# The next tile's gate matmuls between the last projection and the layer-norm statistics

## Chip, cores and metric

One Trainium2 chip, all 8 cores (NeuronCores), one program. Each core does its own part and none waits for another. The metric is device time in microseconds (us) of the slowest core, from one launch. Engines are named TensorE (PE), VectorE (DVE), ScalarE (ACT), GpSimd (POOL) and SyncE (SP); matmul results go to PSUM banks, everything else lies in SBUF.

## The reference

Input: 16384 tokens of 1024 channels. One block of linear attention, a layer norm, a mixture of 8 experts with 2 chosen per token, another layer norm.

```python
xx = shift(x, 1)                                   # the token before
k, v, r = ((x * m + xx * (1 - m)) @ W.T for m, W in ((mk, Wk), (mv, Wv), (mr, Wr)))
state = k * v + exp(time_decay) * state            # a scan over the tokens, per channel
o = r * (time_first * (k * v) + state)
out = ((o - mean(o)) / sqrt(var(o) + eps) * g + b) @ Wo.T
x1 = layernorm(x + out)
scores = sigmoid(x1 @ gate.T)                      # 8 experts, the 2 best are taken
y = sum over the 2 chosen e: (relu((x1 * score_e) @ up_e.T) ** 2) @ down_e.T
result = layernorm(x1 + y)
```

## The kernel before

Each core takes 2048 tokens, in four tiles of 512 (t = 1 to 4), with a tile 0 ahead that only warms the scan's state. Channels lie on the partitions in 8 blocks (`KC`). After the four tiles comes the expert stage (from L444 on TensorE), with gathered tokens and streamed weights; the change doesn't touch it.

The program is one written list per engine, with semaphores between them. Each engine runs its list in order, so the place of a call in a list is its place in time. For one tile TensorE's list (L417 to L430) is:

- `attention(t)`: for each of the 8 channel blocks `mc` three projections, k, v and r, of 8 matmuls 128x512 each (L253). The k and v operands are the mixes of x and its shifted copy. The first r projection waits for the last mix of the tile, `v_mix(t, 23)` (L364). The second block waits, in tiles 3 and 4, for DVE's copy of the gate's result, `v_xg` (L380).
- in tile 1 only, the two small folds `mean` and `bias` (L306), the second of which waits for the last product of O.
- `stats(t)`: 64 small matmuls (L393, L396) that sum O, O times a folded gate matrix, and O squared per token. It waits for O's last block (`v_o`, DVE L546) and for the last square (`a_osq`, ScalarE L1104).
- `out_proj(t)`: 64 matmuls 128x512 (L410) in four blocks of 128 tokens, each block followed by DVE's residual sum `zed` (L645). Blocks 2 and 3 wait for the sums of blocks 0 and 1, whose PSUM banks they take. In tile 1 it also waits for the scaled Wo (DVE L584).
- `x_gate(t + 1)`: the routing logits of the raw input of the next tile, 32 matmuls of 128x8 in float32 (L267), each two records in the profile (64 in all). It waits for the next tile's x (`d_x`), for ScalarE's copy of k in tile 1 (bank 1), and at t + 1 = 4 for a table (bank 6). `x_gate(1)` stands alone, between `attention(0)` and `attention(1)` (L416).

DVE, in the same tile: per channel block `chain` (L520) makes k times v (L526, from v in PSUM and ScalarE's copy of k), the scan (L531), the weighted sum (L539) and O (L546). From block 6 on it also makes the next tile's mixes (L516). After the last block come `norm0` (L603, waits for the statistics), the four residual sums with their norms (L645 to L668), the routing, and the rest of the mixes of tile t + 1, up to number 23. `norm0b` (L613) waits for ScalarE's square root. Then the next tile starts: DVE copies the gate's result in tile 2 ahead of the first block, in tiles 3 and 4 behind it (`x_gate`, L596).

ScalarE copies k (L1098), squares O (L1104), scales x for the mixes (L1133, at most four ahead of DVE), takes roots, normalises (L1150), and at the tile's end computes the scores (L1110), ahead of the next tile's first copy of k. The first residual sum (L645) needs the output projection's first block, the root, and GpSimd's addition of x and a constant (L1280). SyncE loads the x of tile t + 2 when the last mix of tile t + 1 and `p_xg(t + 1)`, the gate's end, are there (`x_free`, L1442).

Of the kernel before, what the change touches and what calls it, by code (L numbers as in the profile page):

```python
# [88 lines left out]
def view(t, first, *dims, partitions=128):  # L89

    return bass.AP(t, first, [[t.shape[1], partitions], *[list(d) for d in dims]])
# [16 lines left out]
def build_once(known):  # L108
# [17 lines left out]
    with st:  # L126
# [33 lines left out]
        def c(name, a=0, b=None):  # L160
            lo, hi = CST[name]
            return CONST[:, lo + a:(hi if b is None else lo + b)]
# [75 lines left out]
        def up(name, *event):  # L238
            return sg[name].up(*event)

        def at(name, *event):
            return sg[name].sem, sg[name].at(*event)
# [3 lines left out]
        LAST = NT - 1  # L246
# [3 lines left out]
        def _(eng):  # L250
# [6 lines left out]
            def x_gate(t):  # L257

                eng.wait_ge(sem["d_x"], 16 * t)
                bank = 1 if t == 2 else 6  # L260
                if t == 2:
                    eng.wait_ge(*at("a_k", 1, KC - 1))
                if t > 3:
                    eng.wait_ge(*at("v_tok", t - 3))
                for j in range(4):
                    for k in range(KC):
                        ins = T_.matmul(P[bank][:, j * 8:(j + 1) * 8], XT[:, k, 1 + j * 128:129 + j * 128],  # L267
                                        c("gate", k * 8, k * 8 + 8),
                                        start=(k == 0), stop=(k == KC - 1))
                ins.then_inc(*up("p_xg", t))  # L270

            def fold(step):

                if step == "n":
                    eng.wait_ge(sem["d_wn"], 16)
                    eng.wait_ge(*at("v_set", "gate"))
                    eng.wait_ge(*at("v_xg", 1))
                    for kc in range(KC):
                        for mc in range(KC):
                            ins = T_.matmul(P[6][:, kc * 16:kc * 16 + 16], WNT[:, mc, kc * 128:kc * 128 + 128],  # L280
                                            GATEB[:, mc * 16:mc * 16 + 16],
                                            start=(mc == 0), stop=(mc == KC - 1))
                if step in (0, 1):
                    if step == 0:
                        eng.wait_ge(sem["d_wo"], 16)
                    else:
                        eng.wait_ge(*at("v_fold", "sum"))
                    for kc in range(KC):
                        ins = T_.matmul(P[7 - step][0:2, :], view(CONST, CST["g"][0] + kc, [8, 2]),  # L289
                                        WOS[:, kc, step * 512:step * 512 + 512],  # L290
                                        start=(kc == 0), stop=(kc == KC - 1))
                if step == "e":
                    eng.wait_ge(*at("v_fold", "nb"))
                    eng.wait_ge(*at("v_set", "ones"))
                    eng.wait_ge(*at("a_sums", 0))
                    T_.matmul(P[7][:, 0:128], ONES, NB, start=True, stop=True)
                    ins = T_.matmul(P[7][:, 128:192], ONES, c("gate"), start=True, stop=True)
                if step in ("mean", "bias"):
                    if step == "mean":
                        eng.wait_ge(*at("v_fold", "e"))  # L300
                        eng.wait_ge(*at("a_sums", 1))
                        eng.wait_ge(*at("v_set", "to"))
                    else:
                        eng.wait_ge(*at("v_o", 1, KC - 1))
                    for n in range(2):
                        ins = T_.matmul(P[(6 if step == "mean" else 4) + n], (TO_G if step == "mean" else TO_B)[0:2, :],  # L306
                                        SUMS[0:2, n * 512:n * 512 + 512], start=True, stop=True)
                ins.then_inc(*up("p_fold", step))

            def rank(t):  # L310
                eng.wait_ge(*at("v_pre", t))
                if t > 1:
                    eng.wait_ge(*at("v_dst", t - 1, "d"))
                T_.matmul(P[7][:, 64:96], TRI, BOTH[:, :], start=True, stop=False)
                T_.matmul(P[7][:, 64:96], ONEB, PRE[:, :], start=False, stop=True
                          ).then_inc(*up("p_rank", t))

            def tokens(t, bank, first, some):

                if t > 1 and t < LAST and some[0] == 0:  # L320
                    eng.wait_ge(*at("v_tok", t - 1))
                opens, closes = (4, 3) if t == LAST else (0, 7)
                for h in some:
                    eng.wait_ge(*at("v_hot" if t == LAST and h >= 4 else "g_hot", t, h))
                    table = HOTL if t == LAST and h >= 4 else HOT
                    for part in (1, 2):
                        ins = T_.matmul(P[bank][:, first:first + 128], table[:, (h % 4) * 384:(h % 4) * 384 + 128],
                                        table[:, (h % 4) * 384 + part * 128:(h % 4) * 384 + part * 128 + 128],
                                        start=(h == opens and part == 1), stop=(h == closes and part == 2))
                    ins.then_inc(*up("p_tok", t, h))  # L330
# [54 lines left out]
            def stats(t):  # L385
                eng.wait_ge(*at("v_o", t, KC - 1))
                eng.wait_ge(*at("a_osq", t, KC - 1))
                if t == 1:
                    eng.wait_ge(sem["d_cstb"], 16)
                    eng.wait_ge(*at("v_fold", "mb"))  # L390
                for j in range(4):
                    for kc in range(KC):
                        T_.matmul(P[0][:, 32 * j:32 * j + 17], O[:, kc, j * 128:(j + 1) * 128], MB[:, kc, :],  # L393
                                  start=(kc == 0), stop=(kc == KC - 1))
                    for kc in range(KC):
                        ins = T_.matmul(P[0][:, 32 * j + 17:32 * j + 18], OSQ[:, kc, j * 128:(j + 1) * 128],  # L396
                                        ONEB[:, 0:1], start=(kc == 0), stop=(kc == KC - 1))
                ins.then_inc(*up("p_stat", t))

            def out_proj(t):  # L400
                if t == 1:
                    eng.wait_ge(*at("v_wo", KC - 1))
                for j in range(4):
                    if j >= 2:
                        eng.wait_ge(*at("v_z", t, j - 2))
                    if t == 1 and j == 1:
                        eng.wait_ge(*at("a_cvec"))
                    for n in range(2):
                        for kc in range(KC):
                            ins = T_.matmul(P[2 + 2 * (j % 2) + n], O[:, kc, j * 128:(j + 1) * 128],  # L410
                                            WOT[:, kc, n * 512:(n + 1) * 512],
                                            start=(kc == 0), stop=(kc == KC - 1))
                    ins.then_inc(*up("p_wo", t, j))
# [3 lines left out]
            for t in range(1, NT):  # L417
                attention(t)
                if t == 1:
                    fold("mean")  # L420
                if t == 1:
                    fold("bias")
                stats(t)
                if t == LAST:
                    tokens(t - 1, 6, 128, range(4))
                out_proj(t)
                if t == LAST:
                    tokens(t - 1, 6, 128, range(4, 8))
                if t < LAST:
                    x_gate(t + 1)  # L430
            rank(LAST)
            eng.wait_ge(*at("v_tok", LAST - 1))
            T_.matmul(P[6][:, 0:8], ONEB, CUM[:, :], start=True, stop=True
# [1144 lines left out]
```

## Time and profile before

| | us |
|---|---|
| median of 3 runs | 1153.2 (1151.6 to 1155.15) |
| profiled execution, span of core 0 | 1148.7 |
| spans of the eight cores | 1126.5 to 1148.7 |
| TensorE busy, core 0 | 935.8 (81%) |
| DVE busy | 476.0 (41%) |
| ScalarE busy | 337.3 (29%) |
| L267 (gate matmuls, four groups) | 128 matmuls in 256 records |

The span runs from the first to the last instruction of a core; the timed median also holds what lies around it. In a timeline a row gives the start, the length, engine, line and operation, how many instructions were merged, and in brackets the idle time of the engine before it and who ended that. PEld is the load of a matmul's stationary operand. The granted clock is 1.0 at 2.4 GHz and 0.5 at 1.2 GHz; a window in between holds a change from one to the other.

### The profile page before, as it was taken

What the parts mean: (1) busy time and instruction counts of PE and PEld (TensorE: products, weight loads), DVE (VectorE), ACT (ScalarE), POOL (GpSimd) and SP (SyncE); (2) the same over time, 40 slices, a digit from 0 to 9 for tenths busy, and PEclk for the clock granted to TensorE, in tenths of its full rate; (3) what the DMA queues carried; (4) which work ended last, traced back from release to release, by engine and by line L of the source; (5) the groups of instructions that cost most, each with busy time, mean ns of one, the idle gap of its engine ahead of it and who ended that gap; (6) DMA issues with size and microseconds to landing.
All of it is one profiled execution on the core that took longest, in us unless ns stands there. A gap on an engine that the chain in (4) does not pass through costs nothing.

```text
span 1148.7 us, 16747 instructions; the slowest of 8 cores (1126.5 to 1148.7 us)
## 1 busy us (share of the span) xinstructions
PE 935.8 (81%) x5934; PEld 537.3 (47%) x6009; DVE 476.0 (41%) x999; ACT 337.3 (29%) x524; POOL 286.0 (25%) x291
## 2 busy tenths in 40 slices
PE   0699969979979861899989999997899899999500
PEld 0264326435436430454454644665566566676200
DVE  1576396887877846112212212121111122221295
ACT  1361235165245131221212213121122122121066
POOL 1000030304514653423222231331422322211400
PEclk9979967988987985799989999998899899999855
DMA  9982022303103066789999397797576756131285
GB/s 171 196 234 75 1 74 76 108 1 109 76 1 111 0 109 150 163 146 168 198 169 195 69 159 172 124 203 126 138 147 112 179 106 129 51 125 47 87 309 207
DMA packets 32321, 144.19 MB, mean 126 GB/s; under 512 B 11117, under 2 KB 11245, under 8 KB 26736
## 3 DMA queue, kind: packets, MB, share of 16 engines
q0 software_dynamic: 21808, 102.93, 45.7%
q1 hardware_dynamic: 10432, 40.19, 10.2%
q8 instruction: 49, 0.80, 0.3%
q14 instruction: 32, 0.26, 0.1%
HBM read 415.84 MB, written 23.07 MB: 382 GB/s over the span
## 4 chain that ended last, share of the span: by engine, by line
PE 59%; DVE 17%; DMA 10%; issue 9%; ACT 2%; POOL 1%; DVEq 1%; ACTq 0%; SPq 0%; POOLq 0%
PE U L475 23%; PE U L490 23%; DMA F<-xt 5%; PE U L410 4%; DMA W<-wx,WIDX 4%; PE U L253 4%; DVE W L531 3%; PE U L267 2%; DVE W L539 2%; DVE W L1043 2%; DVE F L516 2%; PE U L450 1%; DVE W L526 1%; PE U L289 1%; DVE W L546 1%
## 5 line engine op out<-in xcount | busy, mean ns | idle before, releaser
L475 PE MATMUL U<-F,W 128*128 128x128 bf16 (+2 forms) x2551 | 295.2, 278 | 23.0 <-DMA W<-wx,WIDX 13.3
L490 PE MATMUL U<-W,F 128*128 128x512 bf16 x1241 | 277.7, 379 | 2.2 <-issue 0.2
L475 PEld LDWEIGHTS U<-F,W 128*128 128x128 bf16 x2560 | 214.9, 100 | 104.8 <-issue 30.4
L253 PE MATMUL U<-F,W 128*128 128x512 bf16 x877 | 204.5, 393 | 45.8 <-DVE F L516 42.5
L1209 ACT ACTIVATE F<-U 128x512 bf16<-128x512 f32 x160 | 95.3, 597 | 343.7 <-PE U L475 317.9
L490 PEld LDWEIGHTS U<-W,F 128*128 128x128 bf16 x1280 | 123.7, 98 | 142.6 <-issue 0.3
L1010 DVE TENSOR_TENSOR F<-F 128x512 bf16<-128x512 bf16 x160 | 68.2, 426 | 247.3 <-ACT F L1209 236.2
L253 PEld LDWEIGHTS U<-F,W 128*128 128x128 bf16 x896 | 89.5, 101 | 157.7 <-issue 63.1
L1017 DVE CAST F<-U 128x1024 bf16<-128x1024 f32 x40 | 49.0, 1225 | 245.9 <-PE U L490 239.8
L1301 POOL DMA_INDIRECT W<-wx,WIDX x80 | 80.8, 1010 | 272.5 <-PE U L475 178.5
L1280 POOL TENSOR_TENSOR W<-W,F 128x1024 f32<-128x1024 f32 x16 | 42.5, 2688 | 192.4 <-ACT F L1176 154.1
L1325 POOL DMA_INDIRECT z<-F,SIDX x40 | 41.2, 1031 | 178.3 <-DVE F L1017 171.2
L1216 ACT ACTIVATE F<-U 128x1024 bf16<-128x1024 bf16 x38 | 38.8, 1022 | 146.4 <-PE U L450 119.0
L516 DVE SCALAR_TENSOR_TENSOR F<-F,SMALL,W 128x512 bf16<-128x512 f32 x88 | 69.6, 824 | 14.4 <-ACT W L1133 13.7
L410 PE MATMUL U<-W 128*128 128x512 bf16 x248 | 65.6, 430 | 10.0 <-DVE W L584 4.9
L1133 ACT ACTIVATE W<-F,CONST 128x512 f32<-128x512 f32 x88 | 58.8, 710 | 16.2 <-DMA F<-xt 13.4
L1098 ACT ACTIVATE W<-U 128x512 f32<-128x512 f32 x40 | 23.6, 591 | 105.6 <-PE U L253 105.6
L410 PEld LDWEIGHTS U<-W 128*128 128x128 bf16 x256 | 27.5, 109 | 46.8 <-issue 24.1
L1269 POOL TENSOR_SCALAR HOT<-CONSTB,RQ 128x128 bf16<-128x128 bf16 x28 | 20.3, 725 | 116.5 <-DVE RQ L758 86.7
L531 DVE TENSOR_TENSOR_SCAN W<-DEC,STATE,W 128x512 f32<-128x512 f32 x32 | 45.0, 1405 | 4.9 <-DVE W L526 4.9
L526 DVE TENSOR_TENSOR W<-U,W 128x512 f32<-128x512 f32 x40 | 27.6, 689 | 45.6 <-PE U L253 38.6
L267 PEld LDWEIGHTS U<-CONST,F 128*128 128x128 f32 x256 | 42.8, 265 | 0.6
(195 smaller groups left out, 638.9 us busy)
## 6 DMA issues: line engine op xcount, KB each, us to landing
F<-xt SPq DMA_DIRECT2D x4, 2052.0 KB, 11.1
W<-xr SPq DMA_DIRECT2D x16, 512.0 KB, 8.7
W<-wx POOLq DMA_DIRECT2D x4, 2048.0 KB
W<-z POOLq DMA_DIRECT2D x16, 512.0 KB, 12.8
out<-W SPq DMA_DIRECT2D x16, 512.0 KB, 2.8
W<-wo SPq DMA_DIRECT2D x1, 4096.0 KB, 41.3
x<-W SPq DMA_DIRECT2D x16, 256.0 KB, 10.1
F<-x SPq DMA_DIRECT2D x1, 3328.0 KB, 11.5
```

Source lines behind the costliest of these rows:

```text
L253: ins = T_.matmul(P[bank], w[:, kc, col * 128:(col + 1) * 128], x[:, kc, :], start=(kc == 0), stop=(kc == KC - 1))
L267: ins = T_.matmul(P[bank][:, j * 8:(j + 1) * 8], XT[:, k, 1 + j * 128:129 + j * 128], c("gate", k * 8, k * 8 + 8), start=(k == 0), stop=(k ...
L410: ins = T_.matmul(P[2 + 2 * (j % 2) + n], O[:, kc, j * 128:(j + 1) * 128], WOT[:, kc, n * 512:(n + 1) * 512], start=(kc == 0), stop=(kc == ...
L475: ins = T_.matmul(P[q % 3][:, i * cols:(i + 1) * cols], w[:, k, (hb % 8) * 128:(hb % 8 + 1) * 128], XTT[g % 2][:, k, off:off + cols], star ...
L490: ins = T_.matmul(P[4 + 2 * (blk % 2) + half], HT[:, k, off:off + 128], w[:, k, :], start=(k == 0), stop=(k == HC - 1))
L516: V.scalar_tensor_tensor((MK, MV, MR)[kind][t % 2][:, kc, :], XT[:, kc, 0:TT], OMT[:, m:m + 1], part(t, m), ALU.mult, ALU.add).then_inc(*u ...
L531: V.tensor_tensor_scan(A[i], view(DEC, mc, [0, TT]), KV[i], STATE[:, mc:mc + 1] if t > 0 else 0.0, ALU.mult, ALU.add).then_inc(*up("v_scan ...
L1010: V.tensor_tensor(HT[:, piece * each:(piece + 1) * each, off:off + cols], rows, rows, ALU.mult).then_inc(*up("v_h", q))
L1017: V.tensor_copy(YB[blk % YRING], U[2 + blk % 2][:, :]).then_inc(*up("v_yb", blk))
L1133: S.activation(part(t, m), XT[:, kc, 1:TT + 1], AF.Identity, scale=c(("tmk", "tmv", "tmr")[kind], kc, kc + 1)).then_inc(*up("a_t", t, m))
L1209: S.activation(RE[q % 2], P[q % 3], AF.Relu).then_inc(*up("a_relu", q))
L1301: G.indirect_dma_start(SLOT[q], None, wx_d, bass.IndirectOffsetOnAxis(WIDX[:, col:col + 1], 0), bounds_check=last_row, oob_is_err=False).t ...
```

## The change

The call of `x_gate(t + 1)` moves from the end of the tile's list, behind `out_proj(t)`, to the place ahead of `stats(t)`, behind `attention(t)` and, in tile 1, behind the two folds. It holds for t = 1, 2 and 3, that is for the gates of tiles 2, 3 and 4. Nothing else is changed: the matmuls, their waits and banks, and the lists of the other engines are the same.

```diff
                 if t == 1:
                     fold("bias")
+                if t < LAST:
+                    x_gate(t + 1)
                 stats(t)
                 if t == LAST:
                     tokens(t - 1, 6, 128, range(4))
                 out_proj(t)
                 if t == LAST:
                     tokens(t - 1, 6, 128, range(4, 8))
-                if t < LAST:
-                    x_gate(t + 1)
             rank(LAST)
```

## Rows read from the trace of the kernel before

**Rows 1.** The page, part 4: the chain that ended last, by engine.

```profile
PE 59%; DVE 17%; DMA 10%; issue 9%; ACT 2%; POOL 1%; DVEq 1%; ACTq 0%; SPq 0%; POOLq 0%
```

**Rows 2.** Span and mean granted clock of the two slowest cores.

```profile
core 0: 1148.7 us, clock 0.897
...
core 3: 1147.8 us, clock 0.900
```

**Rows 3.** Timeline (start us, length us, instruction, idle before), TensorE behind tile 2.

```profile
235.79 0.59 PE L253 MATMUL U<-F,W 128*128 128x512 bf16 x2
...
243.20 0.37 PE L393 MATMUL U<-LASTS,W 128*128 128x17 bf16 x8 [6.82 <-ACT W L1104]
...
245.29 15.76 PE L410 MATMUL U<-W 128*128 128x512 bf16 x62 [0.24 <-issue]
...
260.89 8.63 PE L267 MATMUL U<-CONST,F 128*128 128x8 f32 x64
...
276.08 7.07 PE L253 MATMUL U<-F,W 128*128 128x512 bf16 x32 [1.20 <-DVE F L516]
```

**Rows 4.** Timeline of the same boundary, DVE and TensorE, core 0.

```profile
250.88 1.28 DVE L645 SCALAR_TENSOR_TENSOR W<-U,SMALL,W 128x1024 f32<-128x1024 f32 x1 [1.42 <-PE U L410]
...
274.42 1.42 DVE L516 SCALAR_TENSOR_TENSOR F<-F,SMALL,W 128x512 bf16<-128x512 f32 x2 [0.82 <-ACT W L1133]
...
277.06 0.69 DVE L526 TENSOR_TENSOR W<-U,W 128x512 f32<-128x512 f32 x1 [1.22 <-ACT W L1098]
...
283.92 10.30 PE L253 MATMUL U<-F,W 128*128 128x512 bf16 x47
...
288.74 0.69 DVE L526 TENSOR_TENSOR W<-U,W 128x512 f32<-128x512 f32 x1 [0.24 <-DVE MASK L692]
```

**Rows 5.** Timeline of the boundary behind tile 3, core 0.

```profile
324.10 0.37 PE L393 MATMUL U<-LASTS,W 128*128 128x17 bf16 x8 [7.40 <-ACT W L1104]
...
332.28 1.28 DVE L645 SCALAR_TENSOR_TENSOR W<-U,SMALL,W 128x1024 f32<-128x1024 f32 x1 [1.92 <-PE U L410]
...
342.30 11.28 PE L267 MATMUL U<-CONST,F 128*128 128x8 f32 x64
...
359.74 0.69 DVE L526 TENSOR_TENSOR W<-U,W 128x512 f32<-128x512 f32 x1 [2.34 <-PE U L253]
```

**Rows 6.** Microsecond windows: length, TensorE busy (count), granted clock, DMA share, GB/s.

```profile
149.00:150.00 1.00, 1.00 (x21) 0.50 0.70 205
...
239.00:240.00 1.00, 0.00 (x0) 0.55 0.00 0
...
249.00:250.00 1.00, 1.00 (x5) 0.83 0.00 0
...
266.00:267.00 1.00, 1.00 (x8) 0.70 0.00 0
...
344.00:345.00 1.00, 1.00 (x11) 0.96 0.03 8
```

**Rows 7.** Timeline, x_gate(1), directly behind projections: core 0, then core 6.

```profile
68.92 10.99 PE L267 MATMUL U<-CONST,F 128*128 128x8 f32 x64
...
70.50 10.57 PE L267 MATMUL U<-CONST,F 128*128 128x8 f32 x64
```

**Rows 8.** Timeline of the boundary behind tile 1, core 0.

```profile
146.35 3.18 PE L306 MATMUL U<-W,HOT 2*128 2x512 f32 x4 [2.12 <-DVE W L546]
...
168.01 1.27 DVE L645 SCALAR_TENSOR_TENSOR W<-U,SMALL,W 128x1024 f32<-128x1024 f32 x1
...
175.59 1.28 DVE L645 SCALAR_TENSOR_TENSOR W<-U,SMALL,W 128x1024 f32<-128x1024 f32 x1 [0.34 <-PE U L410]
...
178.70 11.49 PE L267 MATMUL U<-CONST,F 128*128 128x8 f32 x64
...
196.13 0.69 DVE L526 TENSOR_TENSOR W<-U,W 128x512 f32<-128x512 f32 x1 [5.49 <-PE U L253]
```

**Rows 9.** Timeline, the first product of tile 2 on core 3.

```profile
194.43 0.69 DVE L526 TENSOR_TENSOR W<-U,W 128x512 f32<-128x512 f32 x1 [1.76 <-PE U L253]
```

## The prediction

> **What bounds the kernel now.** I read the page first, then the cores, then the boundaries between token tiles, where the moved work lies. The chain that ended last is mostly TensorE with DVE second [rows 1], but that is the whole kernel, and most of it is the expert stage, which the change leaves alone. The eight cores end between 1126.5 and 1148.7 us; cores 0 and 3 are last, 0.9 us apart [rows 2], so a shift of either sets the time. The profiled span is 1148.7 us and the median of the timed runs 1153.2 us; the 4.5 us between them lie around the span, and I carry them over unchanged.
>
> A boundary, after tile 2 on core 0, reads so [rows 3]. The last projection of the tile ends at 236.38. TensorE then stands idle for 6.82 us, until ScalarE's last square of O (L1104) releases the statistics at 243.20. The output projection starts at 245.29, 2.1 us later; its end overlaps the gate's start at 260.89, and the gate takes 8.63 us. Two projections of tile 3 follow, and the third (the first r projection, which needs the last mix, L516) starts at 276.08 after waiting 1.20 us for DVE. So TensorE was ready before DVE was: here the gate costs nothing, it lies beside the DVE and ScalarE tail.
>
> That tail is the path [rows 4]. ScalarE's last square is on it, and the first residual sum (L645), which starts at 250.88 after waiting 1.42 us for the output projection's first block. From there DVE works through sums, norms, routing and mixes with ScalarE, until its last mixes end at 275.84. The first k times v product of tile 3 (L526) starts at 277.06, 1.22 us after that, because ScalarE has to finish the scores before it copies k. After that DVE is never long without work until the tile's end: in tile 3 its products follow at once on other DVE work, and TensorE's idle time falls at the tile's end, where it waits for DVE and ScalarE. Within a tile DVE sets the pace; a product starts late only where the boundary made it late. The path through a boundary is therefore: last product, last square, statistics, first block of the output projection, first sum, tail, first product of the next tile.
>
> **What the change does to that path.** For tiles 1, 2 and 3 it puts 32 float32 gate matmuls (64 records) directly ahead of the statistics. It adds no instruction, no DMA and no semaphore. Three edits have one answer. The gate's own waits cost nothing in the new place: x of the next tile has been in SBUF since before ScalarE's first scalings of it, which run beside the last projections; k's last copy and tile 1's table are done too. No work of another engine's queue is passed. SyncE, which waits for the gate and the last mix before it loads the next x, gets the first earlier, and the mix was and is what comes last, so its loads move with the tail. What is delayed is everything behind the gate on TensorE's queue: the statistics, and behind them the first sum, so the whole tail.
>
> **How long is the gate there?** Its speed hangs on the granted clock. Behind tile 2 the gate (x_gate(3)) began at full clock and the clock fell to its half level (1.2 GHz) at 266.40 (a mean of 0.70 in that microsecond), 5.51 us in; it took 8.63 us. Behind tile 3 the clock fell at 344.92 (0.96), 2.62 us in, and the gate took 11.28 us [rows 3, 5, 6]. Two equations, 5.51a + 3.12b = 64 and 2.62a + 8.66b = 64, give a = 9.0 records per us at full clock and b = 4.7 at half. The gate would be 7.1 us if all at full clock and 13.7 us if all at half: the bounds. The nearest row for the new place is x_gate(1), which already stands directly behind a run of projections: 10.99 us on core 0 and 10.57 on core 6, the longest and the shortest of eight cores [rows 7]. I take 10.8 us behind tiles 2 and 3, and keep 8.6 to 11.5 us, the shortest and the longest of core 0's gates behind an output projection [rows 3, 8].
>
> **Behind tiles 2 and 3.** The idle stretch covers 6.8 us, so the statistics come 10.8 - 6.8 = 4.0 us later at tile 2 (1.8 to 4.7). At tile 3 the stretch is 7.40 us [rows 5], the delay 3.4 us (1.3 to 4.1). The first sum waited for the output projection in both places, 1.42 and 1.92 us [rows 4, 5], so there is no slack and the tail takes all of it. On core 0 the first product of tile 4 waited 2.34 us for TensorE [rows 5], 1.12 us more than the 1.22 us that ScalarE's scores cost anyway, because that gate had been slow. In the new order TensorE is ready long before, so these 1.1 us come back: +2.3 us instead of +3.4.
>
> **Behind tile 1.** Here the bias fold ends at 149.53, when the clock is at half [rows 6, 8]. The gate stands in front of the statistics at the half clock: 13.7 us, to 163.2. The output projection starts 2.1 us later, at 165.3, and the first sum 5.6 us after that (250.88 - 245.29), at 170.9. It was at 168.01, so +2.9. The cover is what held that sum until 168.01 before, the scaling of Wo on DVE and ScalarE's part of the mixes; it hides all but 2.9 us of the gate. The third sum had waited 0.34 us, so the tail ends 2.6 us later. On core 0 the next product had waited 5.49 us for TensorE [rows 8], 4.27 more than ScalarE's 1.22; the new order takes that wait away: 2.6 - 4.3 = -1.7 us. On core 3 it had waited only 1.76 us [rows 9], 0.54 more: 2.6 - 0.5 = +2.1 us.
>
> **The start of the next tile.** The output projection is now followed at once by the first k and v projections, and then TensorE has nothing until the last mix. At tile 2 it goes idle near 249.3 + 15.8 + 16 x 0.22 = 268.6 (0.22 us is 7.07/32 [rows 3]), and the last mix ends at 275.84 + 4.0 = 279.8: some 11 us. In the old stretch the clock fell at 239.1, under 3 us after the last projection, and on resuming it rose again at 249.34, 4.05 us after the output projection began [rows 6]. So the r projection will start at half clock, and 4.05 us at half cost 2.0 us of TensorE. The product of the third channel block (L526, 288.74) has a margin: its v projection ends 16 x 0.219 us after 283.92, at 287.4, so 1.3 us are hidden and 0.7 us pass on [rows 4]. The bounds are 0 and 2.0; I take 0.7 at each of three boundaries, +2.1, the value from the margin.
>
> A rule of the Trainium skill speaks for the change: "TensorE: Matmul & The Clock Gate", in "Why this matters for your kernels", advises against idle gaps between bursts, as the next burst then starts at the low clock. The rows agree for the old gap (half clock when the output projection starts). By that rule the filled gap would save this; it is the second rival below. The same page's Part 2 says that matmuls stay in program order, which is why a late gate holds the statistics.
>
> **The sum.** Core 0: -1.7 + 4.0 + 2.3 + 2.1 = +6.7 us, to a span of 1155.4. Core 3: 2.1 + 4.0 + 3.4 + 2.1 = +11.6 us, to 1159.4. The slowest core so moves by 6.7 if it is core 0 alone and by 10.7 (1159.4 - 1148.7) with core 3. Which core meets a slow gate is chance from run to run, so I take the middle, +8.6 us: 1153.2 + 8.6 = 1161.8 us, 0.75% slower. Everything behind tile 4 starts from its last projection or from the routing, so I expect the shift to arrive whole at the end.
>
> **Rivals.**
> First, a short gate. If the clock stays up as it did at tile 2, the gate takes 8.6 us at tiles 2 and 3 and the delays are 1.8 and 1.3 us. Core 0 then gains or loses -1.7 + 1.8 + 0.2 + 2.1 = +2.4, core 3 +7.3, middle about +4.4: 1157.6 us. Against it stand eight gates out of eight behind projections at 10.57 to 10.99.
>
> Second, the other side: the filled gap keeps the clock up. The gate then takes 7.1 us, the delays shrink to 0.3 and nothing, and the output projection's first block runs at full clock. That lets the first sum start up to 1.4 us earlier at tile 2 (its wait) and 1.9 at tile 3. On core 0, with the slow gates' excess returned (4.3 at tile 1, 1.1 at tile 3), that is -4.3 - 1.1 - 3.3 + 2.1 for the cold starts = -6.6 us; on core 3 -0.5 - 3.3 + 2.1 = -1.7, to a span of 1146.1, 2.6 under the old one. The middle, as above, is -4.6: 1148.6 us. It decides only if the clock holds for over 6 us into the gate; in every gate of the trace it fell earlier.
>
> Third, the cold start passes on whole: 2.0 instead of 0.7 at three boundaries, +3.9 on the forecast: 1165.7 us. For it: TensorE stands idle for some 11 us. Against: the margin of 1.3 us.
>
> Fourth, the shift is absorbed behind the boundary, in the expert stage's waits for weights: 1153 to 1156 us. Against: these loads start from points that shift too. That the change doesn't do what it says has little room, as the order of one queue is what the program issues; if the gate found its operands late it would only be worse.
>
> **How the numbers follow.** Forecast 0.52; short gate 0.15; clock kept 0.06; cold start whole 0.13; absorbed 0.12; something not seen 0.02. A measurement of this kernel tells about 0.3% (3.5 us) from no change. Slower by more than that: 0.52 + 0.13 and two thirds of the short gate, 0.75. Within it: the rest of the short gate and the absorbed case, with half of the unseen, 0.19. Faster: 0.06. The range of the time goes from the absorbed case's lower end to beyond the whole cold start with the longest gates (0.7 + 0.7 more): 1153.0 to 1168.0.
>
> **What would show it.** In the changed profile: gate groups of some 10.8 us at tiles 2 and 3 and 13 to 14 us at tile 1, directly behind L253 or L306; TensorE's wait for L1104 gone from ahead of the statistics; statistics at 247 rather than 243.2; a wait for DVE F (L516) of some 11 us ahead of the third projection, and the half clock behind it; the first product 4 to 5 us later at tile 3. The forecast is wrong if the gate is near 7 us, if the first sum's start does not move with the statistics, or if the shift at tile 4's first product (about 6 us on core 0) is not found at the end.

## The result and the profile after

| | before | changed |
|---|---|---|
| median, us | 1155.44 (6 runs) | 1163.62 (6 runs: 1160.52 to 1165.97) |
| ratio, 95% interval | | 1.0076 (1.0052 to 1.0100) |
| a second measurement, later | 1148.94 | 1159.60, ratio 1.0082 (1.0046 to 1.0118) |
| profiled execution, slowest span | 1148.7 (core 0) | 1159.0 (core 2) |

The change costs 0.76%, some 9 us. The page of the slowest core and the spans (one row for a core) of the changed kernel:

```profile
span 1159.0 us, 16822 instructions; the slowest of 8 cores (1125.7 to 1159.0 us)
...
PE 64%; DVE 13%; DMA 11%; issue 7%; ACT 3%; POOL 1%; DVEq 1%; ACTq 0%; SPq 0%; POOLq 0%
```

```profile
core 0: 1144.1 us, clock 0.902
...
core 2: 1159.0 us, clock 0.894
core 3: 1147.1 us, clock 0.899
```

The chain's shares are much as they were [rows 1]; no view of the whole kernel shows the cause. But the slowest core is now core 2, and cores 0 and 3, the last two before [rows 2], are not. I come back to that. All rows below are of core 0, as ahead, so that they stand against the same core.

The boundary behind tile 2, TensorE's timeline in the changed kernel (it answers to [rows 3]):

```profile
232.81 2.97 PE L253 MATMUL U<-F,W 128*128 128x512 bf16 x12
235.62 10.13 PE L267 MATMUL U<-CONST,F 128*128 128x8 f32 x64
245.60 0.37 PE L393 MATMUL U<-LASTS,W 128*128 128x17 bf16 x8
...
247.69 14.78 PE L410 MATMUL U<-W 128*128 128x512 bf16 x62 [0.24 <-issue]
...
265.37 1.89 PE L253 MATMUL U<-F,W 128*128 128x512 bf16 x8 [1.18 <-DVE F L516]
277.46 4.86 PE L253 MATMUL U<-F,W 128*128 128x512 bf16 x15 [10.21 <-DVE F L516]
```

The idle stretch ahead of the statistics is gone and the gate fills it, but it goes on for longer. The idle time has moved behind the first two projections of the next tile, where it was 1.20 us and is 10.21. The path through DVE, same place (to [rows 4]; before, the last O of tile 2 was the row `241.65 0.69 DVE L546`):

```profile
241.04 0.69 DVE L546 TENSOR_TENSOR W<-U,W 128x512 bf16<-128x512 f32 x1 [0.17 <-DVE W L539]
...
252.28 1.28 DVE L645 SCALAR_TENSOR_TENSOR W<-U,SMALL,W 128x1024 f32<-128x1024 f32 x1 [1.18 <-PE U L410]
...
275.80 1.41 DVE L516 SCALAR_TENSOR_TENSOR F<-F,SMALL,W 128x512 bf16<-128x512 f32 x2 [0.82 <-ACT W L1133]
278.44 0.69 DVE L526 TENSOR_TENSOR W<-U,W 128x512 f32<-128x512 f32 x1 [1.23 <-ACT W L1098]
```

The last O of tile 2 was complete at 241.65 + 0.69 = 242.34 before and is complete at 241.04 + 0.69 = 241.73 now; the first sum starts 252.28 - 241.73 = 10.55 us behind it, where it was 250.88 - 242.34 = 8.54. From there the tail is the same to 0.02 us (26.18 and 26.16 us from the first sum to the next tile's first product). The whole loss of this boundary is the 2.0 us ahead of the first sum.

TensorE's clock in the changed kernel, microsecond windows (to [rows 6]; columns as there):

```profile
149.00:150.00 1.00, 1.00 (x6) 0.50 1.02 242
...
239.00:240.00 1.00, 1.00 (x9) 0.74 0.06 16
...
249.00:250.00 1.00, 1.00 (x5) 0.64 0.00 0
...
270.00:271.00 1.00, 0.00 (x0) 0.60 0.00 0
...
280.00:281.00 1.00, 1.00 (x5) 0.78 0.90 378
```

The clock falls 3.9 us into the gate (0.74 at 239), although TensorE is busy throughout, and it stays at half until the gate ends. The output projection starts at half clock and gets the full one at 249.7, 2.0 us in. A second fall comes in the new idle stretch (0.60 at 270), so the r projection runs at half until 280.4, 3.0 us.

Behind tile 1 (to [rows 8]) and behind tile 3 (to [rows 5]):

```profile
148.79 13.82 PE L267 MATMUL U<-CONST,F 128*128 128x8 f32 x64
...
164.55 15.45 PE L410 MATMUL U<-W 128*128 128x512 bf16 x62 [0.24 <-issue]
...
192.96 7.21 PE L253 MATMUL U<-F,W 128*128 128x512 bf16 x20 [9.51 <-DVE F L516]
...
318.35 10.87 PE L267 MATMUL U<-CONST,F 128*128 128x8 f32 x64
...
362.03 8.26 PE L253 MATMUL U<-F,W 128*128 128x512 bf16 x28 [10.25 <-DVE F L516]
```

```profile
171.50 1.28 DVE L645 SCALAR_TENSOR_TENSOR W<-U,SMALL,W 128x1024 f32<-128x1024 f32 x1
...
363.00 0.69 DVE L526 TENSOR_TENSOR W<-U,W 128x512 f32<-128x512 f32 x1 [1.22 <-ACT W L1098]
```

And TensorE's waits between 60 and 440 us, changed kernel, in total, times, longest:

```profile
PE U L253 <- DVE F L516: 33.7, 6, 10.2
PE U L393 <- ACT W L1104: 7.8, 1, 7.8
```

Before, the wait for L1104 came three times with 21.3 us together; the one that is left is tile 4's, where no gate was moved. Two waits inside tile 1's output projection, 4.9 and 4.2 us, are gone too. In exchange TensorE waits 33.7 us for mixes, where it was 3.1. These waits together are 41.5 us, where they were 33.5: the work that stood beside the tail was taken from there and put on the path.

**Where the time went, over all cores.** For each of the eight cores I took from the timeline the end of a tile's last O (DVE L546), the first sum (L645) and the next tile's first product (L526), and averaged over the cores. "Boundary" is from last O to next first product, "tile" from there to the tile's last O. Each column adds up to its last line, to the rounding (in us):

| | before | changed | changed, again | e3 | e5 | e7 | e9 |
|---|---|---|---|---|---|---|---|
| boundary 1 | 48.8 | 48.0 | 48.2 | 47.9 | 48.1 | 48.6 | 45.1 |
| tile 2 | 46.1 | 47.2 | 46.6 | 45.9 | 46.2 | 46.3 | 46.9 |
| boundary 2 | 34.7 | 37.7 | 37.5 | 34.4 | 38.1 | 33.4 | 33.2 |
| tile 3 | 46.3 | 47.0 | 47.0 | 47.0 | 46.7 | 46.2 | 46.3 |
| boundary 3 | 35.4 | 37.5 | 37.5 | 34.9 | 37.1 | 33.0 | 33.0 |
| tile 4 | 46.9 | 47.8 | 47.8 | 47.8 | 47.2 | 46.8 | 47.0 |
| last O of tile 1 to last O of tile 4 | 258.2 | 265.2 | 264.7 | 257.8 | 263.4 | 254.2 | 251.5 |

This last line is my main measure for the experiments, because the expert stage behind it scatters by more than the effects: from the last O of tile 4 to the end of the span the eight cores take 721 to 744 us in the kernel before and 717 to 744 in the changed one. In the profiles of e1 and e6 cores 2 to 5, and in that of e4 cores 2 and 3, had a granted clock of 0.81 for 110 to 140 us of the tiles, so the means given for these three over the tiles are over their other cores.

### The profile page after: what moved, and what is told of

Read it like the earlier page. It is cut to its first block, busy times and chain, and to the rows that moved or that the text cites. A ratio compares the mean times of both kernels' runs of the same rounds, so it can differ in the third digit from the quotient of the medians.

```text
span 1159.0 us, 16822 instructions; the slowest of 8 cores (1125.7 to 1159.0 us)
## 1 busy us (share of the span) xinstructions
PE 943.2 (81%) x6009; PEld 538.8 (46%) x6009; DVE 476.4 (41%) x999; ACT 336.7 (29%) x524; POOL 281.9 (24%) x291
## 4 chain that ended last, share of the span: by engine, by line
PE 64%; DVE 13%; DMA 11%; issue 7%; ACT 3%; POOL 1%; DVEq 1%; ACTq 0%; SPq 0%; POOLq 0%
PE U L475 23%; PE U L490 23%; PE U L253 8%; DMA F<-xt 5%; DMA W<-wx,WIDX 4%; PE U L410 4%; PE U L267 3%; DVE F L516 2%; DVE W L531 2%; DVE W L1043 2%; PE U L450 1%; PE U L289 1%; DVE W L539 1%; DMA W<-z 1%; DVE PRE L716 1%
## 5 line engine op out<-in xcount | busy, mean ns | idle before, releaser
L490 PE MATMUL U<-W,F 128*128 128x512 bf16 x1280 | 283.2, 380 | 0.0
L253 PE MATMUL U<-F,W 128*128 128x512 bf16 x896 | 211.3, 398 | 74.6 <-DVE F L516 73.2
L1280 POOL TENSOR_TENSOR W<-W,F 128x1024 f32<-128x1024 f32 x16 | 39.8, 2520 | 196.4 <-ACT F L1176 154.8
L516 DVE SCALAR_TENSOR_TENSOR F<-F,SMALL,W 128x512 bf16<-128x512 f32 x88 | 63.3, 751 | 15.8 <-ACT W L1133 15.2
L526 DVE TENSOR_TENSOR W<-U,W 128x512 f32<-128x512 f32 x40 | 27.6, 689 | 44.9 <-PE U L253 37.1
L267 PE MATMUL U<-CONST,F 128*128 128x8 f32 x256 | 44.3, 317 | 0.0
```

Of the source, the lines that this page charges most:

```text
L253: ins = T_.matmul(P[bank], w[:, kc, col * 128:(col + 1) * 128], x[:, kc, :], start=(kc == 0), stop=(kc == KC - 1))
L490: ins = T_.matmul(P[4 + 2 * (blk % 2) + half], HT[:, k, off:off + 128], w[:, k, :], start=(k == 0), stop=(k == HC - 1))
L516: V.scalar_tensor_tensor((MK, MV, MR)[kind][t % 2][:, kc, :], XT[:, kc, 0:TT], OMT[:, m:m + 1], part(t, m), ALU.mult, ALU.add).then_inc(*u ...
```

## The experiments

My theory: the gate matmuls in their new place take longer than what they hide behind; the excess delays the statistics and with them the tail of DVE and ScalarE, which sets the start of the next tile; and the idle time that now lies ahead of the first r projection adds a cold start. Rivals: the cost is the clock that gate matmuls leave behind, not their length; the cost is the same at each boundary; it is absorbed or made in the expert stage.

**Which boundary costs.** e1 moves only the gate behind tile 1:

```diff
+                if t == 1:
+                    x_gate(t + 1)
                 stats(t)
...
-                if t < LAST:
+                if 1 < t < LAST:
                     x_gate(t + 1)
```

> Only the gate behind tile 1 is moved; those behind tiles 2 and 3 stay. My theory (a gate longer than what covers it delays the statistics, and with them the DVE tail): here the 13.8 us gate delays the first residual sum by about 3.6 us, but the first product of tile 2 no longer waits for TensorE (5.5 us on cores with a slow gate, 1.8 to 3.3 on others), so the boundary is worth -1 us as a mean over the cores and the colder start of tile 2 gives about 1 us back: O of tile 4 complete at the same time within 1 us, as a mean of the eight cores, and a ratio of 0.998 to 1.003. Rival (the cost is that of the cold start of the next tile wherever TensorE idles, a third of it at each boundary): ratio 1.002 to 1.004 and O of tile 4 complete 2 to 3 us late.

Last O of tile 1 to last O of tile 4: 259.4 us (four cores), 1.2 over the eight cores of before and 0.8 over the same four (258.6). That is nearer to my theory than to the rival's 2 to 3 us, at the bound of 1 us that I had set. The time decides nothing: the median is 1159.61 beside 1160.66, that chip's runs of the kernel before went from 1142 to 1251 us, and there is no ratio.

e2 moves only the other two:

```diff
+                if 1 < t < LAST:
+                    x_gate(t + 1)
                 stats(t)
...
-                if t < LAST:
+                if t == 1:
                     x_gate(t + 1)
```

> Only the gates behind tiles 2 and 3 are moved; that behind tile 1 stays. My theory: nearly the whole cost of the change sits here. Each boundary delays the statistics by 2.8 to 3.4 us and the tile behind it loses 0.7 to 0.9 us at its start, so O of tile 4 is complete 6 to 7 us later than before as a mean of the cores and the ratio is 1.005 to 1.008. Rival (three equal parts, one for each boundary): two thirds of the whole, ratio 1.004 to 1.005, O of tile 4 about 4.5 us late.

264.1 us, 5.9 over before and 84% of the whole change's 7.0 (I had expected 6 to 7, the rival 4.5). Boundaries 2 and 3 take 37.9 and 38.0 us. So the cost sits behind tiles 2 and 3, and about 1 us behind tile 1. The median is 1165.42 us beside 1160.66, again without a ratio.

**Length or clock.** e3 puts half of the gate ahead of the statistics, behind tiles 2 and 3, and leaves the other half behind the output projection:

```diff
-            def x_gate(t):
+            def x_gate(t, blocks=range(4)):
...
-                for j in range(4):
+                for j in blocks:
...
+                if 1 < t < LAST:
+                    x_gate(t + 1, range(2))
                 stats(t)
...
-                    x_gate(t + 1)
+                    x_gate(t + 1, range(4) if t == 1 else range(2, 4))
```

> The gates behind tiles 2 and 3 are cut in two: two of the four token blocks go ahead of the statistics, two stay behind the output projection; tile 1 as before. My theory: half a gate takes 4 to 5.5 us, less than the 6.8 and 7.4 us in which TensorE waits for the last square, so the statistics start where they did before (3.12 and 2.82 us from the last product to DVE's first reading of them) and the tail isn't delayed: ratio 0.997 to 1.001, O of tile 4 within 1 us of before. Rival (gate matmuls ahead of the statistics cost because they leave the clock at its half level for what follows, not because they are too long): the first residual sum later than before although the gate fits, by 1 us or more, and a ratio of 1.002 or more.

TensorE behind tile 2 in e3, timeline, core 0:

```profile
236.44 3.63 PE L268 MATMUL U<-CONST,F 128*128 128x8 f32 x32
243.41 0.36 PE L395 MATMUL U<-LASTS,W 128*128 128x17 bf16 x8 [3.34 <-ACT W L1108]
...
245.12 16.65 PE L412 MATMUL U<-W 128*128 128x512 bf16 x64
261.61 4.45 PE L268 MATMUL U<-CONST,F 128*128 128x8 f32 x32
...
276.76 5.40 PE L253 MATMUL U<-F,W 128*128 128x512 bf16 x14 [4.72 <-DVE F L520]
```

Half a gate fits: 3.63 us, after which TensorE still waits 3.34 us for the last square. From last O to DVE's reading of the statistics it is 3.12 and 2.82 us, to the hundredth what it was. The first sum comes 5.13 and 5.70 us after that (mean of the cores), 5.08 and 5.83 before. The clock that gate matmuls leave behind costs nothing here, since it was at half before too. 257.8 us in all, 0.4 less than before, but 0.9 of that is boundary 1, which e3 doesn't touch: from the first product of tile 2 on it is 0.5 us over before, where the changed kernel is 7.8 over. The ratio, 1.0018 (0.9946 to 1.0089), decides nothing. So the length of the gate makes the loss ahead of the first sum, and the rival is out there. What e3 doesn't remove is the idle stretch ahead of the r projection (4.72 us in the last row): tiles 3 and 4 take 47.0 and 47.8 us, as long as in the changed kernel.

e4 issues those two gates twice in their new place, for the slope:

```diff
-                for j in range(4):
+                for j in [0, 1, 2, 3] * (2 if t > 2 else 1):
                     for k in range(KC):
```

> The changed kernel with the matmuls of the gates behind tiles 2 and 3 issued twice in a row (the second pass overwrites the first with the same values). My theory: the added 64 records run at the half clock, 13.7 us each time, and every us of them is a us of delay: O of tile 4 complete 27 us later than in the changed kernel, and the time 25 to 29 us over it (ratio to before 1.030 to 1.034). Rival (the shift is partly absorbed behind the four tiles, in the expert stage's waits for weights): the last O moves by 27 us and the time by well under 25 us.

```profile
235.80 24.70 PE L267 MATMUL U<-CONST,F 128*128 128x8 f32 x128
260.35 0.37 PE L393 MATMUL U<-LASTS,W 128*128 128x17 bf16 x8
```

The double gate takes 24.70 us where the single one takes 10.13, 14.57 more, and on the same core DVE reads the statistics 20.40 us behind the last O instead of 5.82, 14.58 more. The last O of tile 4 comes 292.3 us after that of tile 1 (six cores), 27.1 more than in the changed kernel (27.6 by the same six cores), as expected. The time is 1186.64 us beside 1160.66, ratio 1.0304 (1.0148 to 1.0460): (1.0304 - 1.0076) x 1155 = 26 us over the changed kernel. There are only two runs, so the interval allows anything from 8 to 44 us. The profile is narrower: from the last O of tile 4 to the end the eight cores take 727 us as a mean in e4, 734 in the kernel before, 730 and 732 in the two profiles of the changed one, 726 in e7, whose tiles are the shorter ones. The shift in the tiles arrives at the end, then, to within the few us by which this stage scatters; a small absorption is not excluded.

**The cold start.** e5 is the changed kernel with useless dense matmuls in the new idle stretch:

```diff
+                    if t > 1 and mc == 0:
+                        for kc in range(38):
+                            T_.matmul(P[7 if t == 2 else 1], WKT[0][:, kc % 8, 0:128], MK[b][:, kc % 8, :],
+                                      start=True, stop=True)
                     if t > 0:
                         if mc == 0:
                             eng.wait_ge(sem["d_wr"], 16)
```

> The changed kernel with 38 matmuls 128x512 of no use between the first v and the first r projection of tiles 2, 3 and 4, about 8.3 us of the 8.7 to 11.6 us in which TensorE waits there. They keep the clock at its full level. My theory (the cold start costs 2.6 us over three tiles in the changed kernel: the stretch from the first product to the last O grew by 1.1, 0.7 and 0.9 us as a mean of the cores): these stretches go back to 46.1, 46.3 and 46.9 us or below and O of tile 4 comes 2 to 3 us earlier than in the changed kernel, with the statistics as late as before. Rival (these stretches grew for another reason, such as where GpSimd's residual additions fall): no change in them.

```profile
266.32 8.37 PE L363 MATMUL U<-F,W 128*128 128x512 bf16 x38
276.73 5.55 PE L253 MATMUL U<-F,W 128*128 128x512 bf16 x25 [2.05 <-DVE F L520]
```

On this core and tile the r projection now runs at full clock (25 matmuls in 5.55 us, against 15 in 4.86). The tile lines of the table go to 46.2, 46.7 and 47.2; the whole is 263.4 us, 1.7 less than the changed kernel's first profile and 1.3 less than its second, under the 2 to 3 us that I had expected. In tiles 3 and 4 it returns 0.3 and 0.6 of the 0.7 and 0.9 us lost. The time, 1165.08 beside 1160.13, has a ratio of 1.0018 (0.9892 to 1.0144), inconclusive.

Two things in the traces say why it was not more. First, the full clock did not last everywhere. In tile 2 it held at the start on all eight cores, but in tile 3 it fell for 3.4 us around the first product on six of them, and in tile 4 on four. Core 3, tile 3, a window beside the r projection (columns as in [rows 6]):

```profile
276.00:277.00 1.00, 1.00 (x4) 0.67 0.79 164
```

The two cores whose clock held take 46.2 and 46.3 us for tile 3, the other six 46.8 to 46.9; before, the mean was 46.3. So in tile 3 the cold start makes nearly all of the growth.

Second, GpSimd, the rival that I had named. Some DVE instructions of a tile take far longer than their shortest time while GpSimd makes its four additions (L1280), which start when their input has come by DMA. Tile 2, core 0, before and then changed:

```profile
208.57 10.65 POOL L1280 TENSOR_TENSOR W<-W,F 128x1024 f32<-128x1024 f32 x4 [38.27 <-DMA W<-xr]
...
217.12 2.65 DVE L716 TENSOR_TENSOR PRE<-PRE,BOTH 128x8 bf16<-128x8 bf16 x3
```

```profile
209.67 9.49 POOL L1280 TENSOR_TENSOR W<-W,F 128x1024 f32<-128x1024 f32 x4 [40.88 <-DMA W<-xr]
...
212.44 6.74 DVE L716 TENSOR_TENSOR PRE<-PRE,BOTH 128x8 bf16<-128x8 bf16 x3
```

A fourth such addition of 128x8 follows these three at 219.29, just after GpSimd has ended, and takes 0.16 us. Added up over a tile, what DVE's instructions take above the shortest of their line and shape is 7.6, 7.6 and 7.5 us before and 8.0, 7.7 and 7.9 us in the changed kernel (tiles 2 to 4, mean of the cores), and over 80% of it lies in instructions that overlap GpSimd's. Of the 2.6 us by which the tile lines grew, this is 0.9; the other 1.7 are later starts, and e5 returns 1.2 of them. So the cold start costs up to 1.7 us. That GpSimd is what slows DVE there is read from the overlap; no run moves the additions.

**The gap and the gate, each on its own terms.** e6 is the kernel before, with the gate behind tile 1 laid into two idle stretches that aren't on the path:

```diff
                 if t == 1:
+                    x_gate(2, range(2))
                     eng.wait_ge(*at("v_wo", KC - 1))
                 for j in range(4):
+                    if t == 1 and j == 2:
+                        x_gate(2, range(2, 4))
```

> The kernel before with only the gate behind tile 1 moved, to two idle stretches that are off the path: two token blocks between the statistics and the output projection (TensorE waits 4.0 to 4.9 us for the scaled Wo there), two between its second and third block (3.6 to 5.2 us for the first sum). My theory: the first sum of tile 1 stays where it is (9.7 us behind DVE's first reading of the statistics), because it was held by ScalarE and not by TensorE; the wait of the next tile's first product for TensorE (5.5 us on cores with a slow gate, 1.8 to 3.3 on the others) goes down to the 1.2 us of ScalarE, so O of tile 4 is complete 3 to 4 us earlier than before as a mean of the cores, less up to 1 us of cold start; ratio 0.996 to 0.999. Rival (the sums of tile 1 wait for the delayed blocks): the stretch from sum to product stays near 27 us or the first sum is late.

```profile
151.26 6.97 PE L268 MATMUL U<-CONST,F 128*128 128x8 f32 x32
...
166.49 3.63 PE L268 MATMUL U<-CONST,F 128*128 128x8 f32 x32
```

```profile
167.52 1.27 DVE L650 SCALAR_TENSOR_TENSOR W<-U,SMALL,W 128x1024 f32<-128x1024 f32 x1
...
190.85 0.69 DVE L531 TENSOR_TENSOR W<-U,W 128x512 f32<-128x512 f32 x1 [1.12 <-ACT W L1103]
```

The first sum keeps its place (9.7 us behind DVE's reading of the statistics on every core) and the product follows it in 23.3 us on all eight cores, where it was 24.0 to 28.7: boundary 1 is 3.7 us shorter, as expected. But tile 2 then takes 47.4 us, 1.3 more, and of the 3 to 4 us expected only 1.5 arrive (256.7 us, four cores; 1.9 against the same four of before). The ratio, 1.003 (0.996 to 1.010), decides nothing.

e7 fills the gap ahead of the statistics, but with dense work, for tiles 2 to 4:

```diff
             def stats(t):
+                if t > 1:
+                    eng.wait_ge(*at("a_k", t, KC - 1))
+                    for kc in range(28):
+                        T_.matmul(P[1], WRT[:, kc % 8, 0:128], MR[t % 2][:, kc % 8, :], start=True, stop=True)
                 eng.wait_ge(*at("v_o", t, KC - 1))
```

> The kernel before with 28 matmuls 128x512 of no use, about 6.1 us, in the stretch in which TensorE waits for the last square ahead of the statistics of tiles 2, 3 and 4 (6.8 to 7.4 us). This is the rule of the Trainium skill's clock page taken alone: a filled gap, but filled with dense work. My theory: the clock stays at its full level, the output projection's first block takes 3.5 us instead of 5.6, and the first sum comes 1.1, 1.8 and 2.0 us earlier (from DVE's first reading of the statistics 4.0 to 4.3 us instead of 5.1, 5.8 and 6.3); O of tile 4 complete 2 to 3 us earlier, ratio 0.995 to 0.999. Rival (the clock falls anyway, or the first sum is held by ScalarE's root): no change. What the gate matmuls fail to do in the changed kernel is then a matter of the kind of work, not of the gap.

```profile
237.70 6.21 PE L389 MATMUL U<-F,W 128*128 128x512 bf16 x28
244.69 0.35 PE L397 MATMUL U<-LASTS,W 128*128 128x17 bf16 x8 [0.78 <-ACT W L1108]
...
246.30 13.97 PE L414 MATMUL U<-W 128*128 128x512 bf16 x64
```

The output projection takes 13.97 us where it took 15.76 [rows 3], and runs at full clock throughout. So do 12 more of the 16 output projections behind tiles 2 and 3; on core 2 twice and on core 5 once the clock still fell, 0.8 to 1.0 us in. Behind tiles 2 and 3 the first sum comes 4.15 and 4.38 us after DVE's reading of the statistics instead of 5.08 and 5.83, and the tail behind it is 0.4 and 0.9 us shorter. 254.2 us, 4.0 less than before (0.3 of it at boundary 1, which the edit doesn't touch). Behind tile 4 it gained nothing: 6.25 us, 6.30 before, against my 2.0 us. The window behind the fill shows why:

```profile
404.00:405.00 1.00, 1.00 (x35) 0.85 0.00 0
```

On core 0 the fill ends at 401.3 with the clock full, TensorE waits 1.7 us for the last square, and the clock falls at 404.7, within the statistics. Small matmuls for the tokens (L327) still lie between, and the output projection starts at 405.95, at half clock. So it does on seven cores, and on core 3 the clock falls 0.04 us in. The median is 1159.43 beside 1160.13, without a ratio.

e8 joins e6 and e7.

> The two edits before this one together: the tile-1 gate in its idle stretches and the dense matmuls ahead of the statistics of tiles 2 to 4. My theory: the gains add, O of tile 4 complete 5 to 7 us earlier than in the kernel before and the sums of tile 4 another 2 us, ratio 0.992 to 0.996, faster than both kernels. Rival (what is gained at one boundary is given back at the next start of a tile, where TensorE then waits longer and starts cold): no more than 3 us.

251.5 us, 6.7 less than before: 4.0 of e7 and 2.7 more. The gains add in the tiles; the further 2 us that I expected in the sums of tile 4 did not come. The chip's scatter hid it in the time (1158.77 beside 1160.13, no ratio), so I ran it on another chip, with one more edit (e9): 36 useless matmuls ahead of the first r projection of tile 2.

```diff
+                    if t == 2 and mc == 0:
+                        for kc in range(36):
+                            T_.matmul(P[7], WKT[0][:, kc % 8, 0:128], MK[b][:, kc % 8, :], start=True, stop=True)
```

> The kernel with the tile-1 gate in its idle stretches and dense matmuls ahead of the statistics of tiles 2 to 4, and with 36 more matmuls of no use ahead of the first r projection of tile 2, where TensorE then waits 9.0 to 9.9 us. My theory: the stretch from first product to last O of tile 2 goes from 47.0 to 46.1 us as a mean of the cores, the rest stays, and O of tile 4 is complete some 7 to 8 us earlier than in the kernel before, counted from O of tile 1; the slowest core 0.4 to 0.8% faster (ratio 0.992 to 0.996), if the cores aren't disturbed more than those of before. Rival (the slowest core is set by the expert stage alone, whatever the four tiles do): ratio 0.998 to 1.002.

```profile
149.62 6.97 PE L268 MATMUL U<-CONST,F 128*128 128x8 f32 x32
...
165.10 3.63 PE L268 MATMUL U<-CONST,F 128*128 128x8 f32 x32
...
232.18 6.21 PE L394 MATMUL U<-F,W 128*128 128x512 bf16 x28
```

251.5 us again: the new fill moved tile 2 from 47.0 to 46.9 us only, not to 46.1. The start is no longer what makes it long. Without DVE's time above its shortest (counted as under e5) tile 2 takes 38.5 us, as in the kernel before, and 39.2 in e8: the fill gave its 0.7 us. But that time went from 7.8 to 8.4 us (7.6 before), in instructions that overlap GpSimd's additions, as this one, which took 2.65 before:

```profile
208.03 6.72 DVE L728 TENSOR_TENSOR PRE<-PRE,BOTH 128x8 bf16<-128x8 bf16 x3
```

Whether moving GpSimd's additions would free this is not tested. The time is 1140.10 us beside 1148.94, ratio 0.9911 (0.9877 to 0.9946): 0.9% faster than the kernel before, and faster than the changed one.

The changed kernel again, in the same comparison:

> The changed kernel itself once more, on the chip and beside the runs of the kernel before that the last one has. My theory: O of tile 4 complete 6 to 8 us later than before, counted from O of tile 1, and a ratio of 1.004 to 1.010, as in its first measurement. Rival (that ratio was the chip's scatter): 1.000 to 1.003.

1159.60 us, ratio 1.0082 (1.0046 to 1.0118); 264.7 us. The first measurement was not scatter.

## Why the prediction was right, and where it wasn't

**The path.** Held. The boundary is set from last O through statistics and first block to the first sum, and the tail behind it is untouched (26.18 and 26.16 us). e3 and e4 show the length of what stands ahead of the statistics to be the cause, with a slope of one where it outlasts the wait.

**Tile 1.** The total held closely, its parts less so. The gate took 13.82 us (13.7 foreseen). From last O to next product core 0 went from 49.9 to 47.9 us, -2.0 (-1.7 foreseen), core 3 from 45.8 to 47.9, +2.1 (+2.1 foreseen). But the first sum came 3.65 us later, not 2.9, and the sums behind it followed faster, so that the tail ended 2.3 us later, not 2.6: two misses of opposite sign.

**Tiles 2 and 3: the delay was mis-sized.** The gates took 9.9 to 11.0 us on the eight cores (8.7 to 11.3 in the second profile; 10.8 foreseen from `x_gate(1)`; in this profile that one took 9.6 to 11.0 too, so its narrow band had been chance). Last O to DVE's reading of the statistics grew by 3.0 and 2.8 us, not 4.0 and 3.4. I also let the first sum start a fixed 5.6 us behind the output projection. The clock came back sooner on core 0 (2.0 us in instead of 4.05) and gave it 0.7 us there; over all cores the distance changed by +0.4 at tile 2 and -0.3 at tile 3. The boundaries cost 3.0 and 2.1 us as a mean. On core 0 they cost 2.0 and 1.5 where the sum had 4.0 and 2.3.

**The cold start.** Idle stretches of 9.5 to 10.3 us came on core 0 (some 11 foreseen), and the half clock behind them. The tile lines grew by 1.1, 0.7 and 0.9 us, 2.6 in all (2.1 foreseen), but only some 1.7 of it are later starts; the other 0.9 are DVE instructions that ran longer beside GpSimd, a term that the sum did not have.

**The shift at the end.** Core 0 came to +5.6 us and core 3 to +9.9 between last O of tile 1 and last O of tile 4 (6.7 and 11.6 foreseen), the mean to +7.0, and +6.5 in the second profile. Core 0 is near its sum partly by luck: its boundaries came to +1.4 where the sum had +4.6, its tile lines to +4.2 where it had +2.1. e4 shows the shift at the end, as closely as that stage's scatter allows.

**Which core is last: this step was wrong.** I took the slowest core from cores 0 and 3. In the changed profile core 0 ended 4.6 us earlier than before although its last O lay 5.6 us later, and core 2 was last. The time of the expert stage changed by up to 16 us for a core (core 4, 734 to 718 us) and redrew the order. What held is that a shift of all cores moves their slowest by as much; the middle of two cores' sums (+8.6) came near the measured 8.2 us (and 10.7 in the second measurement) without a reason for the choice of these two.

**The rivals.** The short gate did not come in the first profile; in the second it did on two cores behind tile 2 (8.8 and 8.7 us). The clock did not hold through any moved gate, so the filled gap gave nothing back. The Trainium skill's advice against gaps ("TensorE: Matmul & The Clock Gate", "Why this matters for your kernels") is not refuted by that: e7 fills the same gap with dense matmuls, and there the output projection starts at full clock on every core and boundaries 2 and 3 shrink by 1.3 and 2.4 us. In this case the gap was worth filling, but not with gate matmuls. No absorption was seen, though a few us of it would be hidden in the scatter.

## What to carry to other kernels

Before work is moved into a wait, compare its length there, at the clock that it will have there, with the wait, and ask whose path the next instruction on that engine is on; an engine's idle time is not free if the filling outlasts it. Look also at what the work leaves behind: here it had stood beside a tail of another engine, where it cost nothing, and taking it away opened idle stretches of 10 us and cold starts. Work that can be cut goes in pieces into several stretches (half a gate fits where a whole one doesn't; in e3 that cost some 0.5 us, in e6 it gained 1.5 to 1.9). And where one stage scatters more than the effect, measure at a point ahead of it, as a mean over the cores.

## What the runs showed that I had not expected

That a moved gate leaves the clock no better than an empty gap does. On every core the output projection behind a moved gate starts at half clock, as it did behind the empty gap, and at tiles 2 and 3 the full clock comes 3.8 and 4.0 us in as a mean, where it was 3.7 and 4.6. TensorE is busy throughout the gate behind tile 2 on core 0, yet the clock fell 3.9 us in; behind tile 1 it stayed at its half level for all 13.82 us. With 128x512 bfloat16 matmuls in the same stretch the output projection started at full clock on all eight cores behind tiles 2 and 3 (e7).

A few microseconds of work that is thrown away can pay: the 56 useless matmuls behind tiles 2 and 3 in e7 took 3.7 us off those two boundaries, because the stretch that they fill would otherwise leave the next block, which is on the path, at half clock.

And that tiny DVE instructions can cost microseconds by where they fall: three 128x8 additions took 2.65 us or 6.7 us, by how many of them ran while GpSimd was adding.
